# Attention with the exponentials as the stationary operand, and rotation on VectorE

## The diff under test

The values matmul swaps its operands: blocks of 128 tokens of the exponentials become stationary and the values, with two columns of ones behind their 128 (stored that way in HBM; 129 are used), become moving. So output and row sums come out in token layout, in four blocks of two PSUM banks. The row sums on VectorE, the swap matmuls, and `pe_fin` go; the half swap of the rotation is done by two VectorE multiplications over 64 partitions each. VectorE takes over the eviction of the feed-forward. Values have two buffers, keys are loaded in quarters, and the order of loads and stores on the sync queue differs. The transposes of the second layernorm go to `pF[1]`, and in the last tile to two halves of `st[1]`.

```diff
     def pe_pv(t, G):
         u, p = divmod(G, 16)
+        kk = u // 4
         t.wait_ge(s_exp, G + 1)
-        if u % 4 == 0 and p % 8 == 0:
-            t.wait_ge(s_vl[p // 8], 16 * (u // 4 + 1))
         if p == 0:
-            t.wait_ge(s_oev, u)
+            if u % 4 == 0:
+                t.wait_ge(s_vl[kk % 2], 16 * (kk // 2 + 1))
+            t.wait_ge(s_x1, u)
         for c in (0, 1):
-            mm = t.matmul(pO[:], vb[:, 2 * p + c, :], PT[G % NPT][:, c * 512:(c + 1) * 512],
-                          start=(p == 0 and c == 0), stop=(p == 15 and c == 1))
+            for b in range(4):
+                mm = t.matmul(pOt[b][:, 0:129], PT[G % NPT][:, c * 512 + b * 128:c * 512 + b * 128 + 128],
+                              vb[kk % 2][:, 2 * p + c, 0:129],
+                              start=(p == 0 and c == 0 and b % 2 == 0), stop=(p == 15 and c == 1 and b % 2 == 1))
         mm.then_inc(s_pv, 1)
...
-    def pe_fin(t, u):
...
-        for c in range(4):
-            t.matmul(pM[:, 256 + c:257 + c], hib[:, c * 128:(c + 1) * 128], ones_b[:], start=True, stop=False)
-            t.matmul(pM[:, 256 + c:257 + c], lob[:, c * 128:(c + 1) * 128], ones_b[:], start=False, stop=True)
-        for c in range(4):
-            tr = t.transpose(pMb[:, c * 128:(c + 1) * 128], osb[:, c * 128:(c + 1) * 128], idb[:])
-        tr.then_inc(s_fin, 1)
...
     def pe_ln2_transposes(t, cc, b):
...
-            tr = t.transpose(pMb[:, c * 128:(c + 1) * 128], xn2[:, e * 128:(e + 1) * 128], idb[:])
+            tr = t.transpose(ps2(tt, b)[:, k * 128:(k + 1) * 128], xn2[:, e * 128:(e + 1) * 128], idb[:])
...
+    def ps2(tt, b):
+        return pF[1][:].bitcast(BF16) if tt < 3 else st[1][:, 512 * (b % 2):512 * (b % 2) + 512].bitcast(BF16)
...
     def pe_stage_b(t):
...
-                early = p == 1 and G >= 2
-                if early:
+                if p == 1 and u >= 1:
                     pe_pv(t, G - 2)
+                if p == 3:
+                    pe_pv(t, G - 3)
...
-                if G >= 2 and not early and p != 2:
+                if G >= 2 and p not in (1, 2):
                     pe_pv(t, G - 2)
...
     def dve_qrope(v, j):
...
-        v.tensor_mul(t1[:], qraw[j % 2][:], tab[j % 2][:, 0, :]).then_inc(s_rt, 1)
-        v.wait_ge(s_sw, j + 1)
-        v.tensor_mul(t2[:], pM[:], tab[j % 2][:, 1, :]).then_inc(s_rt, 1)
+        v.tensor_mul(t1[:], qr[:], tb[:, 0, :]).then_inc(s_rt, 1)
+        v.tensor_mul(t2[0:64, :], qr[64:128, :], tb[64:128, 1, :]).then_inc(s_rt, 1)
+        v.tensor_mul(t2[64:128, :], qr[0:64, :], tb[0:64, 1, :]).then_inc(s_rt, 1)
...
     def dve_x1(v, u):
-        v.wait_ge(s_fin, u + 1)
+        v.wait_ge(s_pv, 16 * u + 16)
...
-        v.reciprocal(rl[:], pM[:, 256:260]).then_inc(s_rl, 1)
+        v.reciprocal(rl[:], pOs).then_inc(s_rl, 1)
...
+    def dve_f(v, f):
+        v.wait_ge(s_f, f + 1)
+        if f >= 2:
+            v.wait_ge(s_fo[f % 2], 16 * (f // 2))
+        v.tensor_copy(fo[f % 2][:], pF[f % 2][:]).then_inc(s_fe, 1)
...
+    def sp_k(y, kk, i):
         if kk >= 1:
-            y.wait_ge(s_qk, 64 * kk - (8 if half == 0 else 0))
+            y.wait_ge(s_qk, 64 * kk - 12 + 4 * i)
+        y.dma_start(kb[:, i * 1024:(i + 1) * 1024], k_d[kk % KV, :, i * 1024:(i + 1) * 1024]).then_inc(s_kl[i], 16)
+
+    def sp_v(y, kk):
         if kk >= 1:
-            y.wait_ge(s_pv, 64 * kk - (8 if half == 0 else 0))
+            y.wait_ge(s_pv, max(1, 64 * (kk - 1)))
+        y.dma_start(vb[kk % 2][:], v_d[kk % KV]).then_inc(s_vl[kk % 2], 16)
```

More of the change, by code:

```diff
@@ L34 @@
 FMM = 33
+VP = 130
 NFG = 32
@@ L119, in build_program @@
     bv1 = at("bv1", [128, 512], F32, RB + 66 * K1)
-    ost = [at(f"ost{i}", [128, 512], BF16, RB + (72 + i) * K1) for i in range(3)]
-    bv2 = at("bv2", [128, 512], F32, RB + 75 * K1)
+    ost = [at(f"ost{i}", [128, 512], BF16, RB + (69 + i) * K1) for i in range(3)]
+    osv = [at(f"osv{i}", [128, 4, VP], BF16, RB + 72 * K1 + 512 + 1056 * i) for i in range(3)]
     slot = [at(f"slot{i}", [128, 2, EC, 256], BF16, SB + 32 * K1 * i) for i in range(4)]
-    Wv2 = at("Wv2", [128, EC, 512], BF16, RB + 16 * K1)
+    Wv2 = at("Wv2", [128, EC, 512], BF16, RB + 16 * K1 + 128)
+    bv2 = at("bv2", [128, 512], F32, RB + 70 * K1)
     lab = [at(f"lab{i}", [128, 1024], F32, RB + 4 * K1 * i) for i in range(2)]
@@ L127, in build_program @@
     AcS = at("AcS", [128, EC, 64], BF16, RB + 12 * K1)
-    Bsel = at("Bsel", [128, 1024], BF16, RB + 56 * K1)
-    Bsh = at("Bsh", [128, 1024], BF16, RB + 58 * K1)
+    Bsel = at("Bsel", [128, 1024], BF16, RB + 57 * K1)
+    Bsh = at("Bsh", [128, 1024], BF16, RB + 59 * K1)
     kb = at("kb", [128, S], BF16, RB)
[L132 to L146, removed]
+    vb = [at(f"vb{i}", [128, 32, VP], BF16, RB + 8 * K1 + 64 * VP * i) for i in range(2)]
+    P0 = RB + 8 * K1 + 128 * VP
+    PT = [at(f"PT{i}", [128, 1024], BF16, P0 + 2 * K1 * i) for i in range(NPT)]
+    Q0 = P0 + 2 * K1 * NPT
+    qb = [at(f"qb{i}", [128, 512], BF16, Q0 + i * K1) for i in range(2)]
+    qraw = [at(f"qraw{i}", [128, 512], BF16, Q0 + (2 + i) * K1) for i in range(2)]
+    t1 = at("t1", [128, 512], F32, Q0 + 4 * K1)
+    t2 = at("t2", [128, 512], F32, Q0 + 6 * K1)
+    rp = [at(f"rp{i}", [128, 512], BF16, Q0 + (8 + i) * K1) for i in range(2)]
+    W0 = RB + 48 * K1 + 256
+    Wq = [at(f"Wq{i}", [128, EC, 128], BF16, W0 + 8 * i * K1) for i in range(2)]
+    tab = [at(f"tab{i}", [128, 2, 512], F32, W0 + (16 + 4 * i) * K1) for i in range(2)]
+    xs = [at(f"xs{i}", [128, 4, 128], F32, RB + 72 * K1 + 512 + 2 * i * K1) for i in range(2)]
     Wf = [at(f"Wf{i}", [128, EC, 512], BF16, SB + 32 * K1 * i) for i in range(2)]
@@ L150, in build_program @@
     x1c = [at(f"x1c{i}", [128, 4096], F32, SB + (96 + 16 * i) * K1) for i in range(2)]
[L151 to L155, removed]
+    AxT = at("AxT", [66, 512], BF16, Q0 + 4 * K1)
+    BcT = at("BcT", [66, F], BF16, W0)
+    AcT = at("AcT", [128, EC, 64], BF16, W0 + 8 * K1)
+    fo = [at(f"fo{i}", [128, 512], F32, W0 + (12 + 2 * i) * K1) for i in range(2)]
+    xn2 = at("xn2", [128, 4096], BF16, W0 + 16 * K1)
     st = [nc.alloc_psum_tensor(f"st{i}", [128, 1024], F32) for i in range(2)]
-    pO = nc.alloc_psum_tensor("pO", [128, 512], F32)
+    pO = nc.alloc_psum_tensor("pO", [128, 1024], F32)
     pF = [nc.alloc_psum_tensor(f"pF{i}", [128, 512], F32) for i in range(2)]
-    pM = nc.alloc_psum_tensor("pM", [128, 512], F32)
     psK = [st[0][:, 0:512], st[0][:, 512:1024]]
@@ L164, in build_program @@
     psT = [pF[0][:].bitcast(BF16), pF[1][:].bitcast(BF16)]
-    pMb = pM[:].bitcast(BF16)
+    pOt = [pO[:, 512 * (t // 2) + VP * (t % 2):512 * (t // 2) + VP * (t % 2) + VP] for t in range(4)]
+    pOs = pO[:].rearrange("p (b r) -> p b r", r=512)[:, :, 128:128 + VP + 1:VP]
+    def ps2(tt, b):
+        return pF[1][:].bitcast(BF16) if tt < 3 else st[1][:, 512 * (b % 2):512 * (b % 2) + 512].bitcast(BF16)
     sem = nc.alloc_semaphore
@@ L175, in build_program @@
     s_wv = [sem(f"wv{i}") for i in range(2)]
-    s_k, s_kr, s_kw, s_kt = (sem(n) for n in ("k", "kr", "kw", "kt"))
+    s_k, s_kr, s_kt = (sem(n) for n in ("k", "kr", "kt"))
     s_tk = sem("tk")
+    s_bv = sem("bv")
     s_v, s_ve = sem("v"), sem("ve")
     s_os = [sem(f"os{i}") for i in range(3)]
+    s_ov = [sem(f"ov{i}") for i in range(3)]
     s_sp = [sem(f"sp{i}") for i in range(3)]
@@ L184, in build_program @@
     s_ls = sem("ls")
-    s_kl = [sem(f"kl{i}") for i in range(2)]
+    s_kl = [sem(f"kl{i}") for i in range(4)]
     s_vl = [sem(f"vl{i}") for i in range(2)]
@@ L189, in build_program @@
     s_tb = [sem(f"tb{i}") for i in range(2)]
-    s_q, s_qr, s_sw, s_rt = (sem(n) for n in ("q", "qr", "sw", "rt"))
+    s_q, s_qr, s_rt = (sem(n) for n in ("q", "qr", "rt"))
     s_qs = [sem(f"qs{i}") for i in range(2)]
     s_ql = [sem(f"ql{i}") for i in range(2)]
-    s_qk, s_exp, s_pv, s_oev = (sem(n) for n in ("qk", "exp", "pv", "oev"))
-    s_rs, s_ss, s_hi, s_lo, s_fin = (sem(n) for n in ("rs", "ss", "hi", "lo", "fin"))
+    s_qk, s_exp, s_pv = (sem(n) for n in ("qk", "exp", "pv"))
     s_rl, s_x1 = sem("rl"), sem("x1")
@@ L227, in pe_transposes @@
         tr.then_inc(s_tp, 1)
[L229 to L233, removed]
     def pe_stage_a(t):
-        t.wait_ge(s_cst, 16 * 7)
+        t.wait_ge(s_cst, 16 * 6)
         for j in range(4):
@@ L297, in pe_q @@
             mm.then_inc(s_q, 1)
[L299 to L304, removed]
     def pe_qk(t, u, p):
@@ L311, in pe_qk @@
             if u < H:
-                t.wait_ge(s_rt, 12 * u + 3)
+                t.wait_ge(s_rt, 16 * u + 4)
             else:
                 t.wait_ge(s_ql[u % 2], 16 * ((u - H) // 2 + 1))
-        if u % 4 == 0 and p % 8 == 0:
-            t.wait_ge(s_kl[p // 8], 16 * (u // 4 + 1))
+        if u % 4 == 0 and p % 4 == 0:
+            t.wait_ge(s_kl[p // 4], 16 * (u // 4 + 1))
         if G == 1:
@@ L352, in ln2_batches @@
-    def ln2_batches(s):
```

(197 more changed lines are left out.)

112 lines of the change are left out of this document (21 added, 91 removed).

## The computation

```python
def _rope(t, cos, sin):              # t: (..., 128), halves t1, t2
    return jnp.concatenate([t1 * cos - t2 * sin, t1 * sin + t2 * cos], axis=-1)

h = _layernorm(x)
q = _rope((h @ wq + bq), cos, sin)   # 32 heads of 128
k = _rope((h @ wk + bk), cos, sin)   # 8 heads, each used by 4 query heads
v = h @ wv + bv                      # 8 heads
probs = softmax(q k^T / sqrt(128))
x = x + (probs @ v).reshape(B, S, E)
x = x + ffn(_layernorm(x))           # ffn: x @ kernel + bias + two low-rank terms
```

## Baseline

| what | before |
|---|---|
| median of 3 runs | 5465.23 us |
| the profiled execution's own time | 5468.21 us |
| its span (slowest core) | 5466.7 us |
| TensorE busy | 4823.9 us (88%) |
| VectorE busy | 3480.8 us (64%) |
| ScalarE busy | 2783.6 us (51%) |
| exponential, L543, mean of one | 1117 ns, x2048 |
| row-sum addition, L796, mean of one | 1223 ns, x1792 |
| weight load of the values matmul, L332, mean of one | 99 ns |
| DMA, mean rate | 121 GB/s |

### One profiled run, no edit

The page is one execution under the profiler, slowest core; times in us unless marked ns, Lnnn a source line. Parts: engine busy times, 40 slices in busy tenths (PEclk is TensorE's granted clock), DMA queues, the critical chain, the costliest instruction groups (busy, mean ns, idle before and its releaser), DMA issues.

```text
span 5466.7 us, 79405 instructions; the slowest of 8 cores (5412.4 to 5466.7 us)
## 1 busy us (share of the span) xinstructions
PE 4823.9 (88%) x24384; PEld 2226.8 (41%) x24384; DVE 3480.8 (64%) x4170; ACT 2783.6 (51%) x2865; POOL 149.1 (3%) x206
## 2 busy tenths in 40 slices
PE   1899997899999999996688999687999787999688
PEld 1444443344444444442233444243444343444343
DVE  2555541326666666665777888786889887889500
ACT  1222220014454444544667778675788676788410
POOL 0000000000000000000000000000000000000001
PEclk7999998999999999998889999898999898999799
DMA  8545456834454444545334556425466425456467
GB/s 181 166 146 175 142 144 193 252 81 98 104 114 112 111 99 105 114 112 114 109 79 83 105 113 120 131 66 106 86 131 124 122 57 116 95 122 125 122 118 127
DMA packets 316130, 659.10 MB, mean 121 GB/s; under 512 B 55307, under 2 KB 219147, under 8 KB 291851
## 3 DMA queue, kind: packets, MB, share of 16 engines
q1 hardware_dynamic: 286637, 435.90, 26.8%
q0 software_dynamic: 29088, 218.12, 24.1%
HBM read 707.39 MB, written 131.09 MB: 153 GB/s over the span
## 4 chain that ended last, share of the span: by engine, by line
PE 70%; DMA 16%; DVE 6%; issue 3%; ACT 2%; another core or an unknown queue 1%; SPq 0%; DVEq 0%; ACTq 0%; POOL 0%; POOLq 0%
PE pF L295 16%; PE st L320 13%; PE pO L332 13%; PE pF L410 12%; PE st L251 8%; DMA vb<-v_d 3%; DVE acc L796 3%; DMA out<-fo 2%; PE st L266 2%; DMA qb<-q_d 2%; PE st L282 2%; DMA kb<-k_d 2%; DMA lab<-lA 2%; ACT PT L543 2%; DMA xh<-x_full 1%
## 5 line engine op out<-in xcount | busy, mean ns | idle before, releaser
L543 ACT ACTIVATE PT<-st,shift_b 128x1024 bf16<-128x1024 f32 x2048 | 2259.0, 1117 | 1040.0 <-PE st L320 930.1
L796 DVE TENSOR_TENSOR acc<-acc,PT 128x1024 f32<-128x1024 f32 x1792 | 2192.0, 1223 | 581.9 <-ACT PT L543 471.7
L320 PE MATMUL st<-qb,kb 128*128 128x512 bf16 x4096 | 1248.0, 387 | 164.1 <-ACT PT L543 71.3
L332 PE MATMUL pO<-PT,vb 128*128 128x512 bf16 x4096 | 1244.9, 386 | 103.4 <-DMA vb<-v_d 102.0
L410 PE MATMUL pF<-Wf,xn2T 128*128 128x512 bf16 x4096 | 1120.0, 383 | 17.0 <-ACT fo L560 17.0
L295 PE MATMUL pF<-slot,Wq 128*128 128x512 bf16 x4096 | 1036.4, 379 | 0.0
L320 PEld LDWEIGHTS st<-qb,kb 128*128 128x128 bf16 x4096 | 383.9, 99 | 667.6 <-issue 290.6
L332 PEld LDWEIGHTS pO<-PT,vb 128*128 128x128 bf16 x4096 | 405.2, 99 | 611.1 <-issue 147.1
L410 PEld LDWEIGHTS pF<-Wf,xn2T 128*128 128x128 bf16 x4096 | 403.5, 99 | 514.3 <-issue 42.1
L295 PEld LDWEIGHTS pF<-slot,Wq 128*128 128x128 bf16 x4096 | 400.8, 98 | 483.3
L251 PE MATMUL st<-ring,Wk 128*128 128x512 bf16 x2048 | 464.6, 381 | 0.0
(11 more groups left out here) (72 smaller groups left out, 2231.1 us busy)
## 6 DMA issues: line engine op xcount, KB each, us to landing
Wf<-wff POOLq DMA_DIRECT2D x32, 4096.0 KB, 29.3
xh<-x_full SPq DMA_DIRECT2D x64, 1024.0 KB, 7.2
xnT_d<-ring SPq DMA_DIRECT2D x16, 2048.0 KB, 7.8
Wq<-wq POOLq DMA_DIRECT2D x32, 1024.0 KB, 11.1
slot<-xnT_d SPq DMA_DIRECT2D x16, 2048.0 KB, 17.6
kb<-k_d SPq DMA_DIRECT2D x64, 512.0 KB, 5.2
vb<-v_d SPq DMA_DIRECT2D x64, 512.0 KB, 5.7
tab<-cs_q SPq DMA_DIRECT2D x128, 256.0 KB, 3.6
```

The source lines that it names most:

```text
L320: mm = t.matmul(st[p % 2][:, c * 512:(c + 1) * 512], kb[:, (2 * p + c) * 128:(2 * p + c + 1) * 128], qb[u % 2][:], start=True, stop=True)
L332: mm = t.matmul(pO[:], vb[:, 2 * p + c, :], PT[G % NPT][:, c * 512:(c + 1) * 512], start=(p == 0 and c == 0), stop=(p == 15 and c == 1))
L543: s.activation(PT[G % NPT][:], st[p % 2][:], AF.Exp, scale=1.0 / math.sqrt(128.0), bias=shift_b[:, 0:1]).then_inc(s_exp, 1)
L796: v.tensor_add(acc[:], acc[:], PT[G % NPT][:]).then_inc(s_rs, 1)
```

## On the chip

The kernel now needs 5.0% less time.

The kernel after takes 5202.9 us (median of 5 runs, lowest 5180.56), the one before 5465.23 us on the same chip: ratio 0.9502, 95% interval 0.9458 to 0.9545 (the two medians alone give 0.952). So it is 262 us faster; 335 us were forecast. Runs in which one die ran at a lower clock and took some per cent longer are left out of the ratios.

The account below looks back on a forecast made before the run. The prediction took TensorE to set the pace in the attention stages. It summed 5465 - 50 - 220 - 70 + 20 to about 5140 us, and predicted 5130 us, between 4980 and 5290 us.

Parts of the forecast that it names:

- the loads: Attention stages: two values buffers should remove the 102 us TensorE waits on their load; other loads count within the 220 us.
- the shared bank: PSUM bank shared by the transposes: separate PSUM should remove most of the 39 us of waits.
- TensorE's own work falls by 50 us: Whole kernel: plus 40 us for 129-column matmuls; minus 41 swaps, 29 output transposes, about 20 one-column sums.
- VectorE counts only through waits: VectorE loses 2250 us of row-sum additions, but isn't the bound, so this counts only through waits.
- 220 us of waits go: Feed-forward-carrying attention stages: about 220 of some 300 us of TensorE idle time should go.
- The wait for exponentials falls by half: TensorE's 69 us wait for exponentials falls only by about half, since the exponential itself stays 1.1 us.
- The clock gives 70 us: Fewer TensorE pauses raise the granted clock: half of the missing 6% over 2400 us, about 70 us.
- The values product waits 20 us for VectorE to read the output: Next unit's values product waits for VectorE to read the output from PSUM, an estimated 20 us added.

Follow-up runs that it names:

- the first four kernels: On another chip, ratios to before: after with row sums back 0.9705, with one values buffer 0.956, with both 0.9781; before without row sums 0.9675.

## Looking back

### Why the prediction was right, and where it was too hopeful

The time lay in the range of 4980 to 5290 us; the gain was 262 us where 335 us were forecast. The main cause of the gain, about 100 of the 262 us, is that VectorE no longer adds up the exponentials. In the first 72 steps of each later tile no feed-forward fills TensorE, and VectorE was the busiest engine: 124 us of the 163 us of tile 2's opening. With the additions alone put back into the kernel after, these three openings rose from 335 to 431 us together; with the additions alone left out of the kernel before, they fell from 477 to 370 us, and the whole time to 0.9675 of before (0.9549 to 0.9801). Second comes the second values buffer: with one buffer again, the other 440 steps of the three tiles rose from 1932 to 2002 us (from 1937 to 1999 us on two cores with a like clock), the 90 us of waits for values being back. The whole time doesn't tell this one apart: 0.956 of before (0.946 to 0.966) with one buffer, 0.950 (0.946 to 0.955) with two. Third comes TensorE's own work and what it shared: with additions and one buffer both put back, the kernel still took 0.9781 of before (0.9665 to 0.9897).

That the forecast came near is in part luck. About 100 us of the gain come from the additions, for which the sum had no term; the loads, the shared bank and the clock, on which it counted, gave less than forecast.

- *TensorE's own work falls by 50 us: borne out where it can be seen alone.* Eight matmuls of 129 columns with their own weight blocks take 0.455 us against 0.432 us for two of 512, which costs 2048 x 0.023 = 47 us; the swap matmuls, output transposes and sums that went bring more. In tile 0, where TensorE was busy all the time before (700.00 us of 700 from 1500 us on), 128 swaps, 128 transposes and 256 one-column matmuls went (28, 7 and 7 us at their pace) and 512 steps got longer (12 us), 30 us in sum; the stretch fell by 31 us. In the keys' stage, where 64 swaps (14 us) went, only 3 us were gained. With row sums and one values buffer back, 54 us of the gain were left by the medians of the core spans, but 100 us on the two cores whose clock was as before, so that 54 is near 50 proves nothing. Each weight load still shows 98 ns, and it is hidden: a 129-column matmul starts every 57 ns. The Trainium skill, in "TensorE: Matmul & The Clock Gate", section "Back-to-back issue gap", gives about 81 ns for one of 128 columns with its load in sustained work; the measurement differs and decides.
- *VectorE counts only through waits: too weak.* The forecast read the 64% busy share of the whole and left the additions (2349 us in the trace, not 2250) out of its sum but for waits that name VectorE. In the openings the additions kept back what else VectorE does: before, TensorE waited 30 us of tile 2's 163 us for it, and with the additions put back into the kernel after 26 us of 149.
- *220 us of waits go: right in kind, too large.* The idle time of TensorE in tiles 1 to 3 fell from 303 to 131 us (medians of eight cores), by 172 us. From 2600 us to 5000 us before and 4850 us after, the waits for values (102 us) went and nearly all those on VectorE (93 us before, 6 us after). But the wait for keys rose from 30 to 54 us, and that for exponentials stayed (69 and 66 us). The keys share the DMA engines with 4 MB weight blocks: in each of the six waits for keys that are left there, the weights' queue had held 88 to 92% of the engines' time since a weight block was issued. How that looks is clearest in a wait that both kernels have, at the start of tile 1 (38.2 us before, 39.5 us after): the blocks held 93% of the engines, and 256 KB of keys landed 49 us after their issue. When the blocks were held back until the keys were there, the 39 us of waits for keys turned into 39 us for queries, and the time did not clearly change. The Trainium skill, in "DMA: Bandwidth & Descriptors", section "Queues, rings and completion order", says that each engine serves its queues in turn, a packet at a time; the trace agrees, with 192 packets served to either queue from 2544 to 2580 us, 5.77 MB of weights and 0.10 MB of all else.
- *The wait for exponentials falls by half: wrong.* In tile 2's opening 16 us of it is one wait, and behind it is a load again. The waits of four engines there, after:

```profile
SPq L1007 <- DMA out<-xs: 28.8, 1, 28.8
DVE stat L738 <- DMA x1c<-out: 24.7, 2, 21.1
ACT lnv L501 <- DVE mv L746: 16.3, 2, 15.4
PE st L307 <- ACT PT L496: 27.8, 21, 16.0
```

  The sync queue may load a block of the last tile's output only when the store of its last part has landed, and that takes 29 us, beside weight blocks again (79% of the engines from 3346 to 3378 us). VectorE waits 21 us for the block, ScalarE stands in order behind the statistics of it for 15 us, and TensorE behind the exponential. That the delay costs those 16 us is read from the trace; it was not tried.
- *The clock gives 70 us: right in kind, nearer 56 us.* In two long stretches of the later tiles it rose from 0.93 and 0.95 to 0.98, and TensorE's busy time in tiles 1 to 3 fell from 2198 to 2136 us (medians of eight cores). Of these 62 us the matmuls themselves make some 6 (less 96 output steps of 0.43 us, plus 1536 times 0.023 us).
- *The values product waits 20 us for VectorE to read the output: didn't come.* It waits 0.4 us.
- *Not foreseen:* the stage that makes the second half of the values got 19 us longer, in every run of a kernel with the change (286 to 296 us against 267 to 272 us). TensorE waits there for VectorE's eviction, 56 us instead of 37, and the low-rank blocks that VectorE works on in between land 6.6 us after issue instead of 4.6. Why is open; it was not tried.

### What to carry to other kernels

Look for the busiest engine stretch by stretch: one that is 64% busy over all can hold up a tenth of the span, and work taken off it pays there (107 us of 477) and hardly elsewhere (11 us of 2016 in the other 440 steps). A wait for a load that goes away with a second buffer can come back at the next load as long as large blocks fill the DMA engines, so price the gain by what is left after the neighbours' waits have grown, not by the wait alone. Look at packets too: a small load or store in packets of 0.5 KB that takes turns with packets of 30 KB takes tens of microseconds. Swapping stationary and moving operand to get the output in the layout that is wanted cost 5% in the pace of that matmul, and saved the transposes behind it.

### What the runs showed of the hardware

In the kernels before and after, the granted clock goes with TensorE's pauses. Two stretches of the kernel after:

```profile
core 1: us, PE busy (x) PEld busy (x) DVE busy (x) ACT busy (x) POOL busy (x), PEclk, DMA share, GB/s
3460.00:3510.00 50.00, 50.00 (x445) 31.41 (x444) 6.00 (x18) 39.83 (x36) 2.58 (x3) 1.00 0.27 64
3610.00:3660.00 50.00, 40.11 (x341) 24.70 (x339) 3.91 (x12) 30.39 (x28) 1.69 (x2) 0.90 0.62 132
```

Busy all the time, TensorE has 1.00, the level of 2.4 GHz; with 10 us idle of 50 the mean is 0.90; and in the long wait for keys, from 2560 to 2580 us without a matmul on core 0, it is 0.50, the level of 1.2 GHz. On the chip of the first four kernels there is a loss of another kind. With the additions on VectorE put back:

```profile
core 1: us, PE busy (x) PEld busy (x) DVE busy (x) ACT busy (x) POOL busy (x), PEclk, DMA share, GB/s
3980.00:3990.00 10.00, 10.00 (x77) 6.00 (x75) 7.32 (x11) 6.39 (x7) 0.00 (x0) 0.81 1.04 181
```

Here the granted clock is 0.81 while TensorE is busy throughout. The cores of die 0 ran the 440 steps of the later tiles at 0.93 to 0.94 in this run although TensorE was idle for 34 us of 2002 us only (cores 1 and 2), while cores 6 and 7 of the same run had 0.99. So the clock isn't told by TensorE's idle time alone there. Both kernels with the additions had 0.93 to 0.94 on die 0, both without had 0.96 to 0.97 (one of them with 92 to 124 us idle), which would fit the added work of VectorE. But that is one profile each, die 0 lost some clock without the additions too, and cores 6 and 7 kept 0.97 to 0.99 with them. What brings the 0.81 is open.
